# Rows of B spread over the partitions straight from their place in SBUF, without the scratch tensor in memory

### Which function is being tuned?

```python
xc = silu(conv(xs))                       # u: 256 channels, 1024 positions
proj = u @ W_x.T
d_in, Bm, Cm = jnp.split(proj, [D_INNER, D_INNER + D_STATE], axis=-1)   # D_STATE = 16
delta = jax.nn.softplus(d_in @ W_dt.T + b_dt)
dA  = jnp.exp(delta[..., None] * A)
dBu = delta[..., None] * Bm[:, :, None, :] * u[..., None]
def step(state, inp):
    state = state * dA_t + dBu_t
    y_t = jnp.einsum('bdn,bn->bd', state, c_t)
...
```

### What does the change do?

The step `bout`, its four semaphores and the tensor `b_rows` are gone. Step `b` reads row n of `bcf` in SBUF, on one partition, 128 times, and waits for the step `bcf` itself. The other steps keep their order.

```diff
-w.5 w.0 x.1 w.3 wm w.7 x.2 bout.0 w.4 b.0 b.1 b.3 w.6 x.3 b.2 w.1 b.4 b.6 b.5 b.7 bout.1 b.8 ...
+w.5 w.0 x.1 w.3 wm w.7 x.2 w.4 b.0 b.1 b.3 w.6 x.3 b.2 w.1 b.4 b.6 b.5 b.7 b.8 ...
(bout.2 and bout.3 are taken out of the list in the same way)
-        b_rows_out = [sem(f"b_rows_out{c}") for c in range(NC)]
-        b_rows = nc.dram_tensor("b_rows", (NS, L), F32, kind="Internal").ap()
-                    if kind == "bout":
-                        c = step[1]
-                        sp.wait_ge(*done("bcf", c))
-                        sp.dma_start(cut(b_rows, c), cut(bcf[0:NS, :], c)).then_inc(b_rows_out[c], 16)
                     elif kind == "b":
                         k = step[1]
                         c, n, t0, T = TICKS[k]
-                        sp.wait_ge(b_rows_out[c], 16)
+                        sp.wait_ge(*done("bcf", c))
                         q = far(k)
                         if q >= SLOTS:
                             sp.wait_ge(*done("dbu", k - SLOTS))
-                        sp.dma_start(b_sb[:, q % SLOTS, 0:T], b_rows[n:n + 1, t0:t0 + T].to_broadcast([P, T])).then_inc(
+                        sp.dma_start(b_sb[:, q % SLOTS, 0:T], bcf[n:n + 1, None, t0:t0 + T].to_broadcast([1, P, T])).then_inc(
                             b_full[q % SLOTS], 16)
```

More of the change, by code:

```diff
@@ L165 @@
     "D": """
-w.5 w.0 x.1 w.3 wm w.7 x.2 bout.0 w.4 b.0 b.1 b.3 w.6 x.3 b.2 w.1 b.4 b.6 b.5 b.7 bout.1 b.8 b.11 b.9 b.10 b.13
-b.12 b.15 b.14 b.19 b.16 w.2 b.17 b.18 b.20 b.22 b.21 b.24 b.23 b.27 b.25 bout.2 b.28 b.26 b.33 b.29 b.32 b.31
-b.30 b.34 bout.3 b.37 b.39 b.36 b.40 b.35 b.42 b.38 b.44 b.41 b.43 b.47 b.45 b.48 b.46 b.49 b.50 b.52 b.51 b.53
+w.5 w.0 x.1 w.3 wm w.7 x.2 w.4 b.0 b.1 b.3 w.6 x.3 b.2 w.1 b.4 b.6 b.5 b.7 b.8 b.11 b.9 b.10 b.13
+b.12 b.15 b.14 b.19 b.16 w.2 b.17 b.18 b.20 b.22 b.21 b.24 b.23 b.27 b.25 b.28 b.26 b.33 b.29 b.32 b.31
+b.30 b.34 b.37 b.39 b.36 b.40 b.35 b.42 b.38 b.44 b.41 b.43 b.47 b.45 b.48 b.46 b.49 b.50 b.52 b.51 b.53
 b.55 b.54 b.58 b.59 b.56 b.57 b.62 b.63 b.60 b.61 st.1 st.0 st.2 st.3
@@ L428, in _ @@
                     kind = step[0]
-                    if kind == "bout":
-                        c = step[1]
-                        sp.wait_ge(*done("bcf", c))
-                        sp.dma_start(cut(b_rows, c), cut(bcf[0:NS, :], c)).then_inc(b_rows_out[c], 16)
-                    elif kind == "x":
+                    if kind == "x":
                         c = step[1]
```

### Where does the old version spend its time?

One profiled execution on the slowest core, in us unless ns is written; L12 is line 12 of the kernel. 1 busy time (PEld: TensorE's weight loads), 2 busy tenths in 40 slices (PEclk: granted clock), 3 DMA queues, 4 the chain that ended last, 5 costly groups with the idle time before them and its releaser, 6 DMA issues. The chain is left out here.

```text
span 274.8 us, 4719 instructions; the slowest of 8 cores (265.6 to 274.8 us)
## 1 busy us (share of the span) xinstructions
PE 227.3 (83%) x1170; PEld 183.6 (67%) x1170; DVE 175.5 (64%) x355; ACT 195.1 (71%) x451; POOL 126.7 (46%) x175
## 2 busy tenths in 40 slices
PE   1779865887957759998958688999999999986995
PEld 1457643767746537786837467888888888864774
DVE  2300434979966997887969997989540200268894
ACT  4126964959883899998969999999638543677550
POOL 3111035859839987656598866751031200225200
PEclk9999995597797997999995999999999999999999
DMA  7860896561895103124132213200000000000002
GB/s 152 213 259 1 106 69 183 51 75 43 131 41 73 60 22 101 24 61 72 39 84 51 67 31 80 76 1 4 0 0 2 0 0 2 0 0 1 4 0 76
DMA packets 12970, 15.51 MB, mean 56 GB/s; under 512 B 1616, under 2 KB 11664, under 8 KB 12944
## 3 DMA queue, kind: packets, MB, share of 16 engines
q1 hardware_dynamic: 12512, 14.91, 28.9%
q10 hardware_dynamic: 432, 0.30, 0.4%
HBM read 14.62 MB, written 0.59 MB: 55 GB/s over the span
## 5 line engine op out<-in xcount | busy, mean ns | idle before, releaser
L922 POOL TENSOR_TENSOR state<-du,b_sb 128x512 f32<-128x512 f32 x64 | 80.7, 1271 | 40.9 <-DMA b_sb<-b_rows 26.0
L1074 DVE TENSOR_TENSOR_SCAN state<-bank,carry,state 128x256 f32<-128x256 f32 x96 | 66.3, 734 | 12.7 <-POOL state L922 7.9
L793 ACT ACTIVATE bank<-delta,neg_a 128x256 f32<-128x256 f32 x128 | 55.1, 468 | 14.6 <-DVE state L1074 13.7
L686 ACT ACT_TABLE_LOAD x37 | 47.5, 1283 | 2.8 <-issue 2.1
L1082 DVE TENSOR_TENSOR prod<-state,bank 128x512 f32<-128x512 f32 x64 | 41.7, 668 | 2.3 <-PE bank L579 2.1
L932 POOL TENSOR_TENSOR root<-ssq,minus_half 128x2 f32<-128x2 f32 x20 | 14.4, 718 | 62.2 <-ACT xn L690 62.2
L584 PE MATMUL bank<-C,prod 128*128 128x128 f32 x256 | 39.7, 296 | 1.5 <-DVE prod L1082 1.5
L584 PEld LDWEIGHTS bank<-C,prod 128*128 128x128 f32 x256 | 33.6, 155 | 5.2 <-DVE prod L1082 2.4
L480 PE MATMUL bank<-h,H 128*128 128x256 f32 x128 | 30.3, 383 | 1.6 <-ACT xn L697 1.0
L480 PE MATMUL bank<-hc,W 128*128 128x256 f32 x96 | 28.6, 416 | 2.6 <-ACT hc L815 1.3
L480 PE MATMUL bank<-g,H 128*128 128x256 f32 x128 | 30.3, 382 | 0.4 <-ACT hc L815 0.3
(11 more groups left out here) (141 smaller groups left out, 338.4 us busy)
## 6 DMA issues: line engine op xcount, KB each, us to landing
b_sb<-b_rows SPq DMA_DIRECT2D x64, 128.0 KB, 4.2
H<-in_h SPq DMA_DIRECT2D x4, 512.0 KB, 9.5
W<-in_w SPq DMA_DIRECT2D x2, 482.0 KB, 12.6
g<-in_wmod SPq DMA_DIRECT2D x1, 640.0 KB, 11.3
h<-in_prep SPq DMA_DIRECT2D x1, 512.0 KB, 7.5
W<-in_w SPq DMA_DIRECT2D x2, 256.0 KB, 9.3
out<-xr SPq DMA_DIRECT2D x4, 128.0 KB, 1.8
x_in<-in_x SPq DMA_DIRECT2D x3, 128.0 KB, 10.7
```

Of the source, the lines that this page charges most:

```text
L686: nc.scalar.preload_act_table_set(table[0])
L793: nc.scalar.activation(da_of(k, d), delta[:, d, t0:t0 + T], ACT.Exp, scale=neg_a[:, d * NS + n:d * NS + n + 1]).then_inc(mine(step), 1)
L922: last = nc.gpsimd.tensor_tensor(state[:, k % RING, :, 0:T], du[:, :, t0:t0 + T], b_sb[:, q % SLOTS, None, 0:T].to_broadcast([P, ND, T]), ...
L1074: last = nc.vector.tensor_tensor_scan(tile, da_of(k, d), tile, carry[:, n, d:d + 1] if c else 0.0, ALU.mult, ALU.add)
```

### How fast was the old version?

| what | before |
|---|---|
| time, median of 3 runs | 278.29 us (278.25 to 279.41) |
| the profiled execution's own time | 276.6 us |
| its span, slowest core | 274.8 us (cores 265.6 to 274.8) |
| TensorE (PE) busy | 227.3 us (83%) |
| ScalarE (ACT) busy | 195.1 us (71%) |
| VectorE (DVE) busy | 175.5 us (64%) |
| GpSimd (POOL) busy | 126.7 us (46%) |
| bytes moved by DMA | 15.51 MB, mean 56 GB/s |

### What was predicted before the run?

DMA queue bounds the scan at 5.2 us per row: first row landed near 33, 63 more take 328, end at 361; plus 89.2 behind, 450; less about 5, plus 3.5 from span to median: 448 us, range 400 to 485.

### What happened to the run time?

Run time went up by 41.2%.

The changed kernel takes 393.15 us (median of 4 runs, 392.37 to 404.51) against 278.27 us of the kernel before; the ratio is 1.412 (95% interval 1.406 to 1.418). It is 41% slower. In some runs, like the one of 404.51 us, four of the eight cores have a lower clock than the others and take longer; such runs are left out of every ratio. The profiled execution has a span of 391.5 us, and the cores lie close together, from 387.2 to 391.5 us.

What follows compares the result with a forecast made beforehand.

Steps and rivals of the forecast that it cites:

- The direction and the bound: Scan of 64 ticks: rows at 5.2 us against a 2.4 us pace make the DMA queue the bound; slower 0.83.
- the queue that stays full: DMA queue in the scan: always full of rows of B, so the six slots don't help.
- The price of a row from one place: Each spread row of B: 128 reads of 1 KB from one partition at 40.5 ns, 5.2 us.
- The number of rows that pay it: Scan, behind the first row landed near 33 us: 63 more at 5.2 us, 328 us, end at 361.
- The other terms: Rest of the sum: 5.2 us per row, queue always full, 89.2 us less about 5 behind the scan.
- The removed part: Before the scan: store holding first rows from 26.54 to 28.02 us, and large load behind it; worth 2 to 4 us.
- The strongest way to the other side: Spreading in the scan: reads served in parallel at 0.32 us, only store and wait go, 275 us; faster had 0.13.
- The stretch behind the last row: After the scan: 89.2 us without rows of B, less about 5, as TensorE has no backlog left.

### Why the prediction had the cause right and missed its range

The main cause, outright: spreading a row from one SBUF partition makes 128 reads of 1 KB at one place, and one group of four neighbouring partitions serves only 27 GB/s, 4.9 to 5.0 us for the 128 KB, where the scan needs a row every 2.4 us. With the same 128 KB in as many packets, but one row from each of the 128 partitions, the kernel took 260.95 us and a copy landed after 2.0 us; with all rows read from partitions 0 to 3 it took 453.64 us; as changed, 393.15 us.

- **The direction and the bound: right, but for the queue that stays full.** The prediction said that the DMA queue would bound the whole scan and that the six slots wouldn't help, since the queue stays full. The last row's reader starts 114.0 us later than before (299.6 against 185.6 us), nearly all of the 116.7 us that the span grew, and the chain of waits has DMA at 41%. But the queue stood empty for 13.9 us of the scan while the next row waited for a slot; whether more slots would win that back was not tried.

- **The price of a row from one place: close, for a reason that the runs don't show.** The prediction took 5.2 us, by the rate of one DMA engine (25.3 GB/s, 40.5 ns per KB) times 128. With all 64 rows from partitions 0 to 3, the trace shows 4.97 us. But the limit is one that four neighbouring partitions share, and that its rate of 27 GB/s lies near an engine's 25.3 is luck for the sum. The Trainium skill ("SBUF — State Buffer", section "Door 1: The DMA port swizzle") gives four neighbouring partitions one port of about 27 GB/s; the trace agrees, with 27 GB/s in a stretch of 90 us.

- **The number of rows that pay it: wrong, and this is the step that failed.** The prediction multiplied 5.2 us by all 63 rows behind the first, as if no row could overlap with the next. The rows lie on partitions 0 to 15, four groups of four, and where neighbours in the queue read from different groups, they overlap. In the changed kernel 19 us in which all rows come from partitions 12 to 15 show 27 GB/s, and 3.9 us with rows from partitions 8 and 3 at once show 76 GB/s. With only the tick's state index permuted, so that neighbours come from different groups, the kernel took 335.4 us, 58 us less than as changed. From the first landing to the last are 263.9 us, 13.9 of them with an empty queue; the other 250 us are 4.0 us a row. Against 63 x 4.97 = 313 us the overlap saved 63 us.

- **The other terms nearly cancel, and that is luck.** The lower price (4.97 for 5.2) took off 14 us, the empty queue added 14 us, and the stretch behind the last landing was 9 us longer than the 89.2 - 5 = 84.2 us of the sum. So the miss of 55 us (448 to 393) is close to the overlap alone. In the same way the kernel with all rows from partitions 0 to 3, where none overlaps, took 453.64 us, 6 us from the predicted 448: 14 us less by the price, 11 us more by the empty queue, some 9 us more behind the last row.

- **The removed part: not seen.** The prediction gave the store, its wait and the delayed load 2 to 4 us. With fast copies in place of the spreading, the kernel took 261.45 us with store and waits and 260.95 us without; by the ratios to the kernel before (0.942 and 0.933, intervals overlapping) the difference is about 2 us. So 2 us are neither shown nor excluded. In the changed kernel the first row left 0.8 us earlier, and its reader moved from 34.6 to 34.5 us.

- **The strongest way to the other side: its condition was false, and its time too high.** If spreading had been served in parallel, 275 us were forecast, since only the store was thought to be lost time. A row took 4.97 us where all came from one group, not 0.32. Copies that do land fast (2.0 us, one row from each of the 128 partitions) give 261 us. The 26.0 us for which GpSimd stood waiting for rows in the kernel before were named but not counted as a gain.

- **The stretch behind the last row: wrong by 8 us, and the wrong way.** It was taken as 89.2 us less about 5, as TensorE would have no backlog left; the 5 had no row behind it. It measured 91.9 us behind the last reader's start. TensorE had as much left to do as before (429 matmuls in the stretch against 427), so no backlog was saved. And the 2.7 us that it grew are TensorE's own: its busy time there rose from 82.49 to 85.19 us. In the first 19.4 us it was busy without a pause in both kernels, but at a granted clock of 1.00, the full 2.4 GHz, before and of 0.88 on average after the change, where it had stood waiting for rows just before (busy for 8.9 us of the 20 up to 300 us). With all rows from partitions 0 to 3 the stretch is again long, 92.3 us; with the fast copies and no store it is 89.3 us at a clock of 1.00.

The rows for the last point, before and then after: first 19.4 us and the whole stretch behind the last reader's start (busy time of the engines, clock, DMA share, GB/s).

```profile
185.60:205.00 19.40, 19.36 (x114) 16.52 (x113) 13.18 (x24) 12.83 (x27) 3.11 (x4) 1.00 0.00 1
185.60:274.80 89.20, 82.49 (x427) 68.63 (x425) 42.90 (x127) 51.24 (x137) 14.67 (x21) 1.00 0.02 7
```

```profile
299.60:319.00 19.40, 19.36 (x102) 16.33 (x102) 11.81 (x21) 12.78 (x24) 3.14 (x5) 0.88 0.00 1
299.60:391.50 91.90, 85.19 (x429) 70.82 (x428) 43.20 (x127) 51.99 (x138) 14.73 (x22) 0.97 0.02 7
```

### What carries over to other kernels?

Price a DMA by the place where it reads, not only by bytes and engines: with all engines reading one SBUF partition the queue moved 27 GB/s here, and the same 128 KB landed after 2.0 us when their source was spread over the 128 partitions. Before multiplying such a price by the number of transfers, look at which group of four partitions each neighbour in the queue reads: reading one group alone gave 453.64 us, four groups in the given order 393.15 us, and the same rows with groups alternating 335.4 us. A rate from a stretch of a few microseconds isn't the rate of a long queue (76 GB/s over 3.9 us, 46 GB/s over 55 us). And busy DMA engines aren't fast ones: at 27 GB/s they showed 80% busy.

### What did the runs show of the hardware beyond that?

- Reading one row of memory 128 times took longer than copying 128 rows of SBUF. In the kernel before a packet held its engine for 0.289 x 16 x 274.8 / 12512 = 102 ns; with the spreading replaced by a copy from 128 SBUF partitions, the same queue with the same number of packets shows 0.190 x 16 x 260.0 / 12512 = 63 ns, and the kernel is 18 us faster. Whether it is the one row or memory as such wasn't tried. The DMA queue's line of the kernel before, which goes into the first number:

```profile
q1 hardware_dynamic: 12512, 14.91, 28.9%
```

- TensorE's granted clock was lower while it stood waiting more: 0.74 of full speed on average between 50 and 300 us after the change, with TensorE 51% busy; 0.88 between 44 and 180 us before, with TensorE 81% busy. In the scan the changed kernel waits for rows, so the clock isn't given a part of the 114.0 us there; no run separates the two. Behind the scan it cost the 2.7 us told above.

The rows of the trace for the second point, of the kernel after the change:

```profile
50.00:300.00 250.00, 128.40 (x627) 104.20 (x628) 121.34 (x208) 122.14 (x263) 103.69 (x139) 0.74 0.71 34
```

and of the kernel before:

```profile
44.00:180.00 136.00, 110.16 (x604) 88.72 (x603) 116.67 (x200) 116.10 (x249) 101.48 (x135) 0.88 0.36 63
```
